# Moving three of 25 gathered columns per chunk of a graph convolution from GpSimd's indirect DMAs to single-column copies on ScalarE and VectorE

## The chip, the cores and the metric

The kernel runs on one core of one Trainium2 chip. The metric is the device time of one execution in microseconds (us). The core's engines are TensorE (PE in the profile, with its weight loads as PEld), VectorE (DVE), ScalarE (ACT), GpSimd (POOL) and SyncE (SP). SP, ACT and POOL also issue DMAs.

## The reference, cut to what matters

Two layers of a graph convolution with maximum aggregation, over 12,500 nodes of 96 features and 400,000 edges of 32 attributes. The edges are sorted by destination; `src` is random.

```python
def _egnn_conv(x, src, dst, edge_attr, W_msg, W_edge, W_root, b):
    msg = x[src] @ W_msg + edge_attr @ W_edge
    agg = jax.ops.segment_max(msg, dst, num_segments=x.shape[0])
    agg = jnp.where(jnp.isneginf(agg), 0.0, agg)
    return agg + x @ W_root + b
...
h = jnp.maximum(_layernorm(x, axis=-1), 0.0)
c1 = jax.nn.leaky_relu(_egnn_conv(h, src, dst, edge_attr, W1_msg, W1_edge, W1_root, b1))
c2 = jax.nn.leaky_relu(_egnn_conv(c1, src, dst, edge_attr, W2_msg, W2_edge, W2_root, b2))
return x + c2
```

## The kernel before, in words

**Stages.** A node stage (layer norm) writes `feat_t`, the features transposed (96 partitions, 12,500 columns of 4 bytes), and `msg_table`, the rows `x @ W_msg`, in HBM. Then come an edge stage, a node stage between the layers, a second edge stage, and a last node stage. The code counts the layers from 0: `layer == 0` is the first edge stage.

**An edge stage.** Each of the 128 partitions has 3,125 consecutive edges, worked in 125 chunks of T = 25 columns; a column is one edge of each partition, 128 edges. Three chunks are in flight (`RING = 3`): chunk k uses slot c = k mod 3, and each engine's loop body holds three chunks. The last chunk (124) has slot 1. For each chunk:

- SP (`ids_loads`, `attr_loads`, `edge_store`) loads `ids`, the source numbers of the chunk, and `picks`, the source numbers of one column, onto one partition; it loads the edge attributes and stores the result `run` of the chunk three before.
- POOL (`gather_edges`, L386) issues one indirect DMA for each of the first 24 columns: 128 rows of `msg_table`, found through `ids`, into `rows`.
- ACT (`edge_pass`) makes column 25 itself. `pick` (L699 to L706) loads 32 node numbers into 32 registers with one instruction (L702); then for each number a register instruction computes an address (L704) and a copy takes one column of `feat_t`, 96 partitions by 1 element, to `pick_t` (L705). ACT also copies the penalties `pen` (L721) and, between two halves of the picks, the transposed attributes from PSUM (L724 to L727).
- PE transposes the attributes (L520), and for each of seven groups of four columns adds into a PSUM bank: attributes times `W_edge` (L540), the gathered rows through an identity (L543), and `pick_t` times `W_msg` for column 25 (L548). It first waits for all gathers of the chunk.
- DVE runs the segmented maximum along the columns (L958, 25 instructions a chunk, each on the one before). In the first layer it also makes one-hot tables (L935, L938) for a histogram of `dst` that PE adds up (L507) and DVE accumulates (L964).

**Order.** Each engine runs its own instruction list in order, with semaphores between them. POOL may start a chunk when its `ids` are there and PE is done with `rows` of the chunk three before. After an edge stage, `mend_seams` waits for all stores of `run` and repairs the partitions' borders (L401, L405).

Of the kernel before, what the change touches and what calls it, by code (L numbers as in the profile page):

```python
# [20 lines left out]

# [6 lines left out]
F32 = mybir.dt.float32  # L28
BF16 = mybir.dt.bfloat16
I32 = mybir.dt.int32  # L30
ACT = mybir.ActivationFunctionType
AX = mybir.AxisListType

P = 128
N, D = 12500, 96
# [10 lines left out]
GT = 5  # L46
# [16 lines left out]
PICKED = 1  # L63
TG = T - PICKED
BATCH = 32
# [18 lines left out]

def freed_columns(g):
# [7 lines left out]
assert P * EPP == E and CHUNKS * T == EPP and LEFT > 0 and len(BANK_OF) == NQ and T % 4 == 1 and P % BATCH == 0  # L93


def build(nc, x, src, dst, edge_attr, w_msg, w_edge, w_root, bias, out):
    with ExitStack() as ctx:  # L97
# [12 lines left out]

        msg_table = [nc.dram_tensor(f"msg_table{l}", (N, D), F32).ap() for l in range(2)]
# [9 lines left out]
        src_columns = src.rearrange("(p k t) -> k t p", p=P, t=T)  # L121
# [4 lines left out]

        ident = sb("ident", [P, P])
# [19 lines left out]
        x_in = rows[0:NP, :, :].rearrange("p c n -> p (c n)")[:, 0:NR * GT * D].rearrange("p (b n) -> p b n", b=NR)  # L147
        node_in = sb("node_in", [P, NR, GT * D])
        msg_out = sb("msg_out", [NP, NR, GT * D])

        feat_t = sb("feat_t", [D + 1, N])
        feat_by_tile = feat_t[:, :].rearrange("d (p n) -> d n p", n=NODES)
        picks = sb("picks", [1, RING, PICKED * P], I32)
        pick_t = sb("pick_t", [D, RING, PICKED * P])
# [42 lines left out]
        ones_made = sem("ones_made")  # L197
        hot_made, hist_done, hist_added = sem("hot_made"), sem("hist_done"), sem("hist_added")
# [17 lines left out]
        class EdgePhase:  # L216

            def __init__(s, name):
                s.attr_loaded, s.ids_loaded = sems(name + "_attr_loaded", RING), sems(name + "_ids_loaded", RING)
                s.picks_loaded, s.picked = sems(name + "_picks_loaded", RING), sem(name + "_picked")  # L220
# [17 lines left out]

        def gathered_by(ph, last, c, t):


            return ph.last_gathered[t // 4] if last and c == LAST else ph.gathered[c]
# [10 lines left out]
        edges = [EdgePhase("edge0"), EdgePhase("edge1")]  # L253
# [5 lines left out]
        def _(sp):  # L259
# [16 lines left out]
            def ids_loads(ph, i, c):  # L276

                k = RING * i + c
                wait_slot(sp, ph.gathered[c], 16 * TG * i)
                sp.dma_start(ids[:, c, :], src_chunks[:, k, :]).then_inc(ph.ids_loaded[c], 16)  # L280

                wait_slot(sp, ph.picked, k - RING + 1)
                with nc.allow_non_contiguous_dma(reason="one column of src on one partition"):
                    sp.dma_start(picks[:, c, :].rearrange("o (a p) -> o a p", p=P),
                                 src_columns[bass.ds(k, 1), TG:T, :]).then_inc(ph.picks_loaded[c], 16)

# [42 lines left out]
            with sp.Fori(1, NSTEPS) as it:  # L329
                norm_loads(it)  # L330
            for c in range(RING):
                ids_loads(edges[0], 0, c)
# [12 lines left out]
        def _(pool):  # L345
# [28 lines left out]
            def gather_edges(ph, table, tables_stored):  # L374
# [4 lines left out]
                def step(i, slots=RING, last=False):  # L379
                    for c in range(slots):  # L380
                        pool.wait_ge(ph.ids_loaded[c], 16 * (i + 1))

                        wait_slot(pool, ph.msg_ready, NQ * (RING * (i - 1) + c + 1))
                        apart(pool)
                        for t in range(TG):
# [40 lines left out]

            gather_edges(edges[0], msg_table[0], norm.stored)
# [8 lines left out]
        def _(pe):  # L436
# [74 lines left out]
            def edge_pass(ph, layer):  # L511
                def step(i, slots=RING, last=False):
                    for c in range(slots):
                        k = RING * i + c

                        pe.wait_ge(ph.attr_loaded[c], 16 * (i + 1))
                        wait_slot(pe, ph.copied, 3 * k)
                        for g, (t, n) in enumerate(QUADS):
                            into = turn_a if g < 4 else turn_b
                            tr = pe.transpose(into[0:n * DE, (g % 4) * P:(g % 4 + 1) * P],  # L520
                                              attr[:, c, t * DE:(t + n) * DE], ident[:, :])
                            if g in (3, NQ - 1):
                                tr.then_inc(ph.turned, 1)
# [4 lines left out]
                        one_by_one = last and c == LAST  # L528
                        if not one_by_one:
                            pe.wait_ge(ph.gathered[c], 16 * TG * (i + 1))  # L530
                        for g, (t, n) in enumerate(QUADS):
                            if one_by_one and layer == 0 and g == HISTOGRAM_LAST:
                                histogram(k)
                            rest = max(0, min(n, TG - t))
# [7 lines left out]
                            if rest:  # L542
                                mm = pe.matmul(to[:, 0:rest * D], ident[:, :], rows[:, c, t * D:(t + rest) * D],  # L543
                                               start=False, stop=True)
                            for u in range(max(t, TG), t + n):
                                if u == TG:
                                    pe.wait_ge(ph.picked, k + 1)
                                mm = pe.matmul(to[:, (u - t) * D:(u - t + 1) * D],  # L548
                                               pick_t[:, c, (u - TG) * P:(u - TG + 1) * P], w_msgs[layer][:, :],
                                               start=False, stop=True)  # L550
                            mm.then_inc(ph.msg_ready, 1)

                step(0)
# [41 lines left out]
        def _(act):  # L595
            act.dma_start(w_msgs[0][:, :], w_msg[0]).then_inc(w_loaded, 16)

# [98 lines left out]

            ids_of = [act.alloc_register(f"pick{n}") for n in range(BATCH)]

            def pick(ph, c, first, last):  # L699

                for at in range(first, last, BATCH):
                    act.load(ids_of, picks[0:1, c, at:at + BATCH])  # L702
                    for n in range(BATCH):
                        node = act.snap(ids_of[n], min_val=0, max_val=N - 1)  # L704
                        ins = act.copy(pick_t[:, c, at + n:at + n + 1], feat_t[0:D, bass.ds(node, 1)])  # L705
                return ins  # L706

            def edge_pass(ph, turned, setup=None):
                def step(i, slots=RING):
                    for c in range(slots):  # L710
                        k = RING * i + c

                        wait_slot(act, ph.msg_ready, NQ * (k - RING + 1))
                        act.wait_ge(ph.picks_loaded[c], 16 * (i + 1))
                        apart(act)
                        pick(ph, c, 0, PICKED * P // 2)
                        if setup is not None and isinstance(k, int) and k == 0:
                            setup()
# [4 lines left out]
                        act.wait_ge(ph.turned, 2 * k + 1)  # L723
                        act.copy(attr_t[:, c, 0:4 * P], turn_a[:, 0:4 * P]).then_inc(ph.copied, 1)  # L724
                        act.wait_ge(ph.turned, 2 * k + 2)
                        act.copy(attr_t[:, c, 4 * P:(NQ - 1) * P], turn_b[:, 0:(NQ - 5) * P]).then_inc(ph.copied, 1)
                        act.copy(attr_t[0:DE, c, (NQ - 1) * P:NQ * P], turn_b[0:DE, (NQ - 5) * P:(NQ - 4) * P]  # L727
                                 ).then_inc(ph.copied, 1)
                        pick(ph, c, PICKED * P // 2, PICKED * P).then_inc(ph.picked, 1)

                act.wait_ge(turned, NT * NG)
                step(0)
                with act.Fori(1, FULL) as i:
                    step(i)
                step(FULL, LEFT)
# [13 lines left out]
        def _(dve):  # L749
# [124 lines left out]
            def prepare_edges():  # L874
                dve.memset(end_ids[:, :, :], ZERO)
# [48 lines left out]
            def edge_pass(ph, layer):  # L924
# [18 lines left out]
                def step(i, slots=RING, last=False):  # L943
                    for c in range(slots):
# [21 lines left out]

                step(0)
# [63 lines left out]
```

## Time and profile before

| | |
|---|---|
| median of 3 runs | 7892.48 us (7892.31 to 7897.89) |
| the profiled execution: its own time | 7905.36 us |
| its span, first to last instruction | 7903.6 us |
| busy share of the span | POOL 75%, ACT 47%, PE 45%, DVE 37%, PEld 29% |
| mean granted TensorE clock | 0.67 of full speed |
| DMA | 750.36 MB, mean 95 GB/s |

Times are of one profiled execution. A busy share counts the instructions that do work; register, branch and semaphore instructions and DMA issues of SP and ACT are not counted, so an engine with a low share can still be fully taken by its own instruction list.

### The profile page before, as it was taken

What the parts mean: (1) busy time and instruction counts of PE and PEld (TensorE: products, weight loads), DVE (VectorE), ACT (ScalarE), POOL (GpSimd) and SP (SyncE); (2) the same over time, 40 slices, a digit from 0 to 9 for tenths busy, and PEclk for the clock granted to TensorE, in tenths of its full rate; (3) what the DMA queues carried; (4) which work ended last, traced back from release to release, by engine and by line L of the source; (5) the groups of instructions that cost most, each with busy time, mean ns of one, the idle gap of its engine ahead of it and who ended that gap; (6) DMA issues with size and microseconds to landing.
All of it is one profiled execution on the core that took longest, in us unless ns stands there. A gap on an engine that the chain in (4) does not pass through costs nothing. (4 is left out here: it accounts for less than half of the span.)

```text
span 7903.6 us, 123956 instructions
## 1 busy us (share of the span) xinstructions
PE 3542.4 (45%) x12882; PEld 2268.6 (29%) x12882; DVE 2892.3 (37%) x7095; ACT 3685.2 (47%) x33142; POOL 5913.8 (75%) x6254
## 2 busy tenths in 40 slices
PE   5454444544445444444644344343433434343343
PEld 4333333333333333333532222222222222222223
DVE  5544444444444444444322222222222222222222
ACT  4444444444444444444344444444444444444441
POOL 6777777777777777777777777777777777777776
PEclk9666666666666666666666666666666666666665
DMA  3333333333333333333323333333333333333333
GB/s 106 96 99 92 97 93 97 96 94 98 93 97 92 97 99 93 97 92 97 85 81 97 92 98 92 96 92 97 99 92 96 92 97 96 93 98 92 96 90 103
DMA packets 359316, 750.36 MB, mean 95 GB/s; under 512 B 182440, under 2 KB 195196, under 8 KB 326716
## 3 DMA queue, kind: packets, MB, share of 16 engines
q0 software_dynamic: 198528, 305.34, 17.6%
q1 hardware_dynamic: 150448, 422.60, 15.3%
q10 hardware_dynamic: 9612, 16.35, 0.7%
q14 instruction: 714, 5.85, 0.2%
q8 instruction: 14, 0.23, 0.0%
HBM read 422.02 MB, written 321.80 MB: 94 GB/s over the span
## 5 line engine op out<-in xcount | busy, mean ns | idle before, releaser
L386 POOL DMA_INDIRECT rows<-msg_table,ids x6000 | 5686.0, 948 | 1855.4 <-issue 1842.0
L705 ACT COPY pick_t<-feat_t 96x1 f32 x32000 | 3310.9, 191 | 2171.5 <-issue 2171.5
L958 DVE SCALAR_TENSOR_TENSOR run<-run,pen,bank 128x96 f32<-128x96 f32 x6250 | 1968.2, 315 | 4737.7 <-PE bank L543 4383.5
L540 PE MATMUL bank<-w_blocks,attr_t 128*128 128x384 f32 (+1 forms) x3500 | 1691.8, 571 | 3305.0 <-DMA rows<-msg_table,ids 3223.3
L540 PEld LDWEIGHTS bank<-w_blocks,attr_t 128*128 128x128 f32 (+1 forms) x3500 | 768.9, 234 | 3950.3 <-issue 3522.6
L543 PE MATMUL bank<-rows,ident 128*128 128x384 f32 x3000 | 1457.9, 573 | 0.0
L724 ACT COPY attr_t<-turn_a 128x512 f32<-128x512 f32 x250 | 146.5, 586 | 1724.6 <-PE turn_a L520 1724.6
L543 PEld LDWEIGHTS bank<-rows,ident 128*128 128x128 f32 x3000 | 695.7, 232 | 556.6 <-issue 286.2
L507 PE MATMUL spare_bank<-hot 128*125 128x100 bf16 x3125 | 362.8, 308 | 885.2 <-DVE hot L938 885.2
L507 PEld LDWEIGHTS spare_bank<-hot 128*125 128x125 bf16 x3125 | 342.6, 228 | 921.1 <-DVE hot L938 920.7
L935 DVE TENSOR_TENSOR hot<-iota_bank,node_p 128x3125 bf16<-128x3125 f32 x125 | 426.6, 3413 | 10.4 <-issue 10.3
L938 DVE TENSOR_TENSOR hot<-iota_bank,node_j 128x2500 bf16<-128x2500 f32 x125 | 344.0, 2752 | 0.0
L418 POOL DMA_INDIRECT node_in<-run_rows,end_ids x200 | 193.5, 968 | 65.9 <-issue 54.3
L520 PE MATMUL turn_a<-ident,attr 128*128 128x128 f32 x1000 | 151.6, 273 | 1.1 <-ACT msg_out L648 0.7
L473 PE MATMUL bank<-w_root,feat_t 97*125 97x96 f32 x400 | 100.3, 436 | 78.4 <-DVE node_in L837 78.4
L520 PE MATMUL turn_b<-ident,attr 128*128 128x128 f32 x750 | 123.4, 274 | 0.0
L520 PEld LDWEIGHTS turn_a<-ident,attr 128*128 128x128 f32 x1000 | 118.8, 148 | 1.6 <-ACT msg_out L648 0.9
L473 PEld LDWEIGHTS bank<-w_root,feat_t 97*125 97x125 f32 x400 | 95.2, 325 | 82.8 <-DVE node_in L837 82.7
L548 PE MATMUL bank<-w_msg,pick_t 96*128 96x96 f32 x500 | 115.4, 312 | 0.0
L462 PE MATMUL bank<-w_msg,feat_t 96*125 96x96 f32 x400 | 98.8, 433 | 1.4 <-ACT feat_t L638 1.4
L837 DVE TENSOR_TENSOR node_in<-node_in,bank 125x480 f32<-125x480 f32 x40 | 26.2, 654 | 199.1 <-DMA node_in<-run_rows,end_ids 199.1
L462 PEld LDWEIGHTS bank<-w_msg,feat_t 96*125 96x125 f32 x400 | 95.6, 326 | 2.6 <-issue 2.1
(96 smaller groups left out, 751.2 us busy)
## 6 DMA issues: line engine op xcount, KB each, us to landing
run_rows<-run SPq DMA_DIRECT2D x248, 1200.0 KB, 4.5
attr<-in_edge_attr SPq DMA_DIRECT2D x250, 400.0 KB, 3.3
rows<-msg_table,ids POOLq DMA_INDIRECT x6000, 2.5
msg_table<-msg_out ACTq DMA_DIRECT2D x40, 234.4 KB
out<-msg_out ACTq DMA_DIRECT2D x20, 234.4 KB
rows<-in_x SPq DMA_DIRECT2D x20, 210.0 KB
msg_out<-in_x SPq DMA_DIRECT2D x20, 210.0 KB
ids<-in_src SPq DMA_DIRECT2D x250, 12.5 KB, 1.7
```

The costliest lines, as they stand in the source:

```text
L386: pool.indirect_dma_start(out=rows[:, c, t * D:(t + 1) * D], out_offset=None, in_=table, in_offset=bass.IndirectOffsetOnAxis(ap=ids[:, c, ...
L418: pool.indirect_dma_start(out=node_in[:, b, j * D:(j + 1) * D], out_offset=None, in_=run_rows, in_offset=bass.IndirectOffsetOnAxis(ap=end_ ...
L462: mm = pe.matmul(bank[b % 2][0:NP, j * D:(j + 1) * D], feat_by_tile[0:D, GT * q + j, :], w_msgs[layer][:, :], start=True, stop=True)
L473: mm = pe.matmul(to[0:NP, j * D:(j + 1) * D], feat_by_tile[:, GT * q + j, :], w_roots[layer][:, :], start=True, stop=True)
L507: mm = pe.matmul(spare_bank[0:NP, 0:NODES], hot_p[:, t, :], hot_j[:, t, :], start=(t == 0), stop=(t == T - 1))
L520: tr = pe.transpose(into[0:n * DE, (g % 4) * P:(g % 4 + 1) * P], attr[:, c, t * DE:(t + n) * DE], ident[:, :])
L540: pe.matmul(to, attr_t[0:n * DE, c, g * P:(g + 1) * P], w_blocks[layer][0:n * DE, 0:n * D], start=True, stop=False)
L543: mm = pe.matmul(to[:, 0:rest * D], ident[:, :], rows[:, c, t * D:(t + rest) * D], start=False, stop=True)
L705: ins = act.copy(pick_t[:, c, at + n:at + n + 1], feat_t[0:D, bass.ds(node, 1)])
L935: dve.tensor_tensor(hot_p, iota_bank[:, 0:NP].unsqueeze(1).to_broadcast([P, T, NP]), node_p[:, bass.ds(T * k, T)].unsqueeze(2).to_broadcas ...
L938: dve.tensor_tensor(hot_j, iota_bank[:, 0:NODES].unsqueeze(1).to_broadcast([P, T, NODES]), node_j[:, bass.ds(T * k, T)].unsqueeze(2).to_br ...
L958: dve.scalar_tensor_tensor(out=run[:, c, t * D:(t + 1) * D], in0=was, scalar=pen[:, c, t:t + 1], in1=bank[BANK_OF[g]][:, s * D:(s + 1) * D ...
```

## The change

POOL gathers 22 columns of each chunk, except that it gathers 23 in slot 2 of the first layer. The last two columns of every chunk are copied by ACT (`ACT_WORD`), and column 23 by DVE (`DVE_WORD`) wherever POOL gathers 22. That makes 2,791 gathers in the first layer and 2,750 in the second, for 3,000 each before.

The addresses come from the chip: at the start ACT loads all of `src` into the space of `rows`, DVE turns the last four columns of each chunk into byte addresses of `feat_t` (4 times the node number plus the place of `feat_t`, which is put at the start of SBUF so that every address has 16 bits), and SP writes them to `pick_words` in HBM, two to a 32-bit word. POOL waits for the addresses before its first gather, since they were made from the space of `rows`. SP then loads the two words of each partition for each chunk, after waits for ACT's and DVE's picks of the chunk three before.

`pick` serves both engines. ACT loads 8 words with one instruction, two batches ahead, and takes both halves of each word; DVE loads 32 words and takes the upper half. Register instructions are written in groups of six addresses, one group ahead of their copies. DVE's picks stand after the one-hots and before the first L958 of the chunk. ACT's attribute copies and PE's transposes are moved one chunk ahead (`attr_out`, `turn_attr`), so that ACT's picks of a chunk are one unbroken run. The DMA scratch space of GpSimd is set to 8,192 bytes for each partition.

```diff
+POOL_COLUMNS = [[22, 22, 23], [22, 22, 22]]
+WORDS = 2
+FROM = T - 2 * WORDS
+DVE_WORD, ACT_WORD = range(WORDS)
...
+def halves(tg, word):
+    return [h for h in range(2) if FROM + 2 * word + h >= tg]
...
+        def pick(engine, copy, c, word, which, size):
+            def loaded(at):
+                words = [engine.alloc_register(f"word{next(serial)}") for _ in range(size)]
+                engine.load(words, picks_by_word[0:1, c, word, at:at + size])
+                return words
...
+                        if h == 0:
+                            engine.reg_alu(address, w, REACH - 1, ALU.bitwise_and)
+                        else:
+                            engine.reg_alu(address, w, 16, ALU.logical_shift_right)
...
+            group = 6 // len(which)
+            ahead = 2 if size < 16 else 1
+            batches = [loaded(b * size) for b in range(ahead)]
+            groups = [(b, g) for b in range(P // size) for g in range(0, size, group)]
+            ready = unpacked(batches[0][0:group], 0)
+            for n, (b, g) in enumerate(groups):
...
+                if nb < len(batches):
+                    ready = unpacked(batches[nb][ng:ng + group], nb * size + ng)
+                for to, column in now:
+                    ins = copy(pick_t[:, c, to:to + 1], feat_bytes[:, bass.ds(column - feat_at, 4)].bitcast(F32))
+                if g + group >= size and (b + 1 + ahead) * size <= P:
+                    batches.append(loaded((b + ahead) * size))
...
@@ edge_pass of PE
+                        if not (last and c == LAST):
+                            turn_attr(*((i, c + 1) if c + 1 < RING else (i + 1, 0)))
...
+                            for u in range(max(t, tg), t + n):
+                                if u == max(tg, FROM + 2 * ACT_WORD):
+                                    pe.wait_ge(ph.picked_by_act, turns(ph.by_act, i, c))
+                                if u == tg and ph.by_dve[c]:
+                                    pe.wait_ge(ph.picked_by_dve, turns(ph.by_dve, i, c))
...
@@ edge_pass of ACT
+                        if ph.by_act[c]:
+                            wait_slot(act, ph.msg_ready, NQ * (k - RING + 1))
+                            act.wait_ge(ph.picks_loaded[c], 16 * (i + 1))
+                            apart(act)
+                            pick(act, act.copy, c, ACT_WORD, halves(ph.tg[c], ACT_WORD), 8).then_inc(ph.picked_by_act, 1)
+                        if not (last and c == LAST):
+                            attr_out(k + 1, (c + 1) % RING)
...
@@ prepare_edges of DVE
+                dve.wait_ge(src_loaded, 16)
+                dve.tensor_scalar(pick_addresses[:, :].rearrange("p (k t) -> p k t", t=2 * WORDS),
+                                  src_i.rearrange("p (k t) -> p k t", t=T)[:, :, FROM:T], 4.0, float(feat_at),
+                                  ALU.mult, ALU.add).then_inc(addresses_made, 1)
...
@@ edge_pass of DVE
+                            if t == 0 and ph.by_dve[c]:
+                                dve.wait_ge(ph.picks_loaded[c], 16 * (i + 1))
+                                apart(dve)
+                                which = halves(ph.tg[c], DVE_WORD)
+                                pick(dve, dve.tensor_copy, c, DVE_WORD, which, 32 // len(which)).then_inc(ph.picked_by_dve, 1)
...
+    nc = bacc.Bacc("TRN2", target_bir_lowering=False, num_devices=1, dynamic_dma_scratch_size=SCRATCH)
```

## Rows read from the trace of the kernel before

**Rows 1.** The page, part 5: line, engine, operation, count | busy us, mean ns | idle before.

```profile
L386 POOL DMA_INDIRECT rows<-msg_table,ids x6000 | 5686.0, 948 | 1855.4 <-issue 1842.0
L705 ACT COPY pick_t<-feat_t 96x1 f32 x32000 | 3310.9, 191 | 2171.5 <-issue 2171.5
L958 DVE SCALAR_TENSOR_TENSOR run<-run,pen,bank 128x96 f32<-128x96 f32 x6250 | 1968.2, 315 | 4737.7 <-PE bank L543 4383.5
```

**Rows 2.** Busy time in a stretch of each edge stage (x instructions).

```profile
1000.00:3800.00 2800.00, 1369.08 (x5608) 891.35 (x5606) 1315.67 (x2627) 1344.42 (x12288) 2117.31 (x2240) 0.67 0.34 95
4100.00:7700.00 3600.00, 1412.54 (x4197) 817.62 (x4196) 943.55 (x2997) 1732.21 (x15840) 2722.23 (x2880) 0.67 0.34 95
```

**Rows 3.** Waits: who waited for whom, total us, times, longest.

```profile
PE bank L540 <- DMA rows<-msg_table,ids: 3223.3, 248, 34.5
POOL rows L386 <- issue: 1842.0, 5999, 13.2
```

**Rows 4.** ScalarE's timeline within one chunk: start, us, what, count, idle before.

```profile
1035.69 0.38 ACT L726 COPY attr_t<-turn_b 128x256 f32<-128x256 f32 x1
1035.95 0.25 ACT L727 COPY attr_t<-turn_b 32x128 f32<-32x128 f32 x1
1037.78 3.27 ACT L705 COPY pick_t<-feat_t 96x1 f32 x32 [1.57 <-issue]
...
1046.19 0.29 ACT L705 COPY pick_t<-feat_t 96x1 f32 x2 [0.19 <-issue]
```

**Rows 5.** Single lines: ns minimum/median/maximum, first and last start (us).

```profile
L386 POOL DMA_INDIRECT rows<-msg_table,ids x6000: 940/947/4216, 81.0 to 7750.8; - x194
...
L702 ACTq TENSOR_LOAD <-picks x1000: 1938/1961/3443, 93.6 to 7740.6; - x167
...
L704 ACTq FUSED_REGOPS  x32000: 44/44/56, 95.8 to 7745.6; - x199
...
L667 ACTq FUSED_REGOPS  x3: 68/78/78, 25.1 to 51.6; - x3
...
L935 DVEq FUSED_REGOPS  x120: 64/64/71, 196.5 to 3768.9; - x120
```

**Rows 6.** Timeline, DVE's one-element instructions side by side.

```profile
109.19 0.15 DVE L901 CAST seam<-part_i 128x1 f32<-128x1 int32 x1
109.26 0.15 DVE L903 TENSOR_TENSOR seam<-edge_f 128x1 f32<-128x1 f32 x1
109.32 0.15 DVE L904 TENSOR_TENSOR seam<-edge_f 128x1 f32<-128x1 f32 x1
```

**Rows 7.** Timeline of the first gathers beside DVE's preparations.

```profile
88.18 1.83 DVE L884 CAST run<-run 128x3125 f32<-128x3125 int32 x1
88.69 2.13 POOL L386 DMA_INDIRECT rows<-msg_table,ids  x1 [0.30 <-issue]
...
96.96 3.40 DVE L890 TENSOR_REDUCE seam<-run 128x1 f32<-128x3125 f32 x1
98.16 0.95 POOL L386 DMA_INDIRECT rows<-msg_table,ids  x1 [0.30 <-issue]
...
110.28 0.95 POOL L386 DMA_INDIRECT rows<-msg_table,ids  x1 [0.30 <-issue]
...
110.80 0.15 DVE L915 CAST seam_ids<-seam 128x1 int32<-128x1 f32 x1
...
111.06 0.15 DVE L917 TENSOR_SCALAR seam<-seam 128x1 f32<-128x1 f32 x1
```

**Rows 8.** Timeline at the end of the first edge stage.

```profile
3843.38 0.95 POOL L386 DMA_INDIRECT rows<-msg_table,ids  x1 [0.31 <-issue]
...
3848.10 1.78 DVE L958 SCALAR_TENSOR_TENSOR run<-run,pen,bank 128x96 f32<-128x96 f32 x5 [2.31 <-PE bank L543]
...
3852.67 0.95 POOL L401 DMA_INDIRECT seam_rows<-run_rows,seam_ids  x1 [8.34 <-issue]
```

**Rows 9.** DMA issues: KB each, median us to landing.

```profile
picks<-in_src SPq DMA_DIRECT2D x250, 0.5 KB, 2.1
```

More of the change, by code:

```diff
@@ L82, in wait_slot, with turns @@
         engine.wait_ge(semaphore, count)
+def halves(tg, word):
+    return [h for h in range(2) if FROM + 2 * word + h >= tg]
+def turns(columns, i, c):
+    each = [int(n > 0) for n in columns]
+    return sum(each) * i + sum(each[:c + 1])
 def freed_columns(g):
@@ L237, in apart, with unpacked @@
             engine.sem_inc(waits_met, 1)
+        serial = itertools.count()
+        def pick(engine, copy, c, word, which, size):
[3 more added lines that the diff above has]
+                return words
+            def unpacked(words, at):
+                columns = []
+                for n, w in enumerate(words):
+                    for h in which:
+                        address = engine.alloc_register(f"address{next(serial)}")
+                        if h == 0:
+                            engine.reg_alu(address, w, REACH - 1, ALU.bitwise_and)
+                        else:
+                            engine.reg_alu(address, w, 16, ALU.logical_shift_right)
+                        column = engine.snap(address, donate=True, min_val=feat_at, max_val=feat_at + 4 * (N - 1),
+                                             guaranteed_mod_val=0, out_of_modulus=4)
+                        columns.append(((2 * word + h) * P + at + n, column))
+                return columns
+            group = 6 // len(which)
[4 more added lines that the diff above has]
+            for n, (b, g) in enumerate(groups):
+                now, ready = ready, None
+                nb, ng = groups[n + 1] if n + 1 < len(groups) else (P, 0)
+                if nb < len(batches):
[4 more added lines that the diff above has]
+                    batches.append(loaded((b + ahead) * size))
+                if ready is None and nb < P:
+                    ready = unpacked(batches[nb][ng:ng + group], nb * size + ng)
+            return ins
         def gathered_by(ph, last, c, t):
@@ L278, in ids_loads @@
                 k = RING * i + c
-                wait_slot(sp, ph.gathered[c], 16 * TG * i)
+                wait_slot(sp, ph.gathered[c], 16 * ph.tg[c] * i)
                 sp.dma_start(ids[:, c, :], src_chunks[:, k, :]).then_inc(ph.ids_loaded[c], 16)
[L282 to L285, printed above, removed]
+                if ph.by_act[c]:
+                    wait_slot(sp, ph.picked_by_act, turns(ph.by_act, i - 1, c))
+                    apart(sp)
+                if ph.by_dve[c]:
+                    wait_slot(sp, ph.picked_by_dve, turns(ph.by_dve, i - 1, c))
+                    apart(sp)
+                with nc.allow_non_contiguous_dma(reason="two words of a partition's row onto one partition"):
+                    sp.dma_start(picks[:, c, :].rearrange("o (p w) -> o p w", w=WORDS),
+                                 pick_words[:, bass.ds(WORDS * k, WORDS)]).then_inc(ph.picks_loaded[c], 16)
             def attr_loads(ph, i, c):
@@ L384, in step @@
                         apart(pool)
-                        for t in range(TG):
+                        for t in range(ph.tg[c]):
                             pool.indirect_dma_start(
@@ L543, in step @@
                                 mm = pe.matmul(to[:, 0:rest * D], ident[:, :], rows[:, c, t * D:(t + rest) * D],
[L544 to L547, printed above, removed]
+                                               start=False, stop=(t + n <= tg))
+                            for u in range(max(t, tg), t + n):
[3 more added lines that the diff above has]
+                                    pe.wait_ge(ph.picked_by_dve, turns(ph.by_dve, i, c))
                                 mm = pe.matmul(to[:, (u - t) * D:(u - t + 1) * D],
-                                               pick_t[:, c, (u - TG) * P:(u - TG + 1) * P], w_msgs[layer][:, :],
-                                               start=False, stop=True)
+                                               pick_t[:, c, (u - FROM) * P:(u - FROM + 1) * P], w_msgs[layer][:, :],
+                                               start=False, stop=(u == t + n - 1))
                             mm.then_inc(ph.msg_ready, 1)
+                turn_attr(0, 0)
                 step(0)
@@ L695, in fin_pass @@
                     step(it)
[L697 to L706, printed above, removed]
@@ L729, in step @@
-                        pick(ph, c, PICKED * P // 2, PICKED * P).then_inc(ph.picked, 1)
+                        if ph.by_act[c]:
+                            wait_slot(act, ph.msg_ready, NQ * (k - RING + 1))
+                            act.wait_ge(ph.picks_loaded[c], 16 * (i + 1))
[3 more added lines that the diff above has]
+                            attr_out(k + 1, (c + 1) % RING)
@@ L731, in edge_pass @@
                 act.wait_ge(turned, NT * NG)
+                if setup is not None:
+                    setup()
+                attr_out(0, 0)
                 step(0)
@@ L734, in edge_pass @@
                     step(i)
-                step(FULL, LEFT)
+                step(FULL, LEFT, last=True)
             norm_pass()
```

85 lines of the change are left out of this document (50 added, 35 removed).

## The prediction

> **What bounds the kernel now.** I read the costliest groups first. POOL's 6,000 gathers are busy for 5686.0 us and idle for 1855.4 us before them, almost all of it "issue" [rows 1]; together that is 95% of the span. In the waits, those 1842.0 us spread over 5,999 gathers, about 0.3 us before each, and no other engine or DMA stands behind them [rows 3]. So POOL runs gather after gather without waiting for anybody. The stretches give its rate: 2,240 gathers in 2,800 us and 2,880 in 3,600 us, 1.250 us each in both layers [rows 2]. A chunk of 24 costs 30.0 us. PE stands on the other side, waiting 248 times for gathered rows, 3223.3 us in all [rows 3]. POOL's gathers are the bound in both edge stages.
>
> From the same stretches I take what DVE has to do in a chunk: 1315.67 us in 2800/30 = 93.3 chunks is 14.1 us in the first layer, and 943.55 us in 120 chunks is 7.9 us in the second [rows 2]. ACT is the engine to read with care. Its busy share is 47%, but it is taken by its instruction list: 32 copies last 3.27 us, so they start (3.27 - 0.19)/31 = 0.099 us apart though each is 191 ns long [rows 1, 4]. Of these 99 ns the register instruction takes 44 [rows 5]; 55 remain for the copy. Ahead of each 32 stands a load of 32 registers, 1.961 us [rows 5], of which 1.57 us shows as idle after the attribute copies [rows 4]: the load ran under their end.
>
> **The change, part by part.**
>
> *Gathers.* 3,000 + 3,000 become 2,791 + 2,750, so 459 fall away at 1.250 us: 573.8 us, if POOL stays the bound. A chunk then costs POOL 22 x 1.250 = 27.5 us, and three chunks of the first layer (22 + 22 + 23) 83.75 us. The profiled execution of 7905.36 us would become 7331.6 us.
>
> *ACT's two columns.* 256 copies a chunk. If each keeps its 55 ns: 14.1 us. Register instructions: 16 batches of 8 words give 48 of them with up to six operations each. Three operations took 44 ns, and ACT's longest register instruction (L667) 78 [rows 5]; I take 90 for six: 4.3 us. Loads: 16 of 8 words. The trace has only loads of 32, at 1.961 us. In proportion to the words, one of 8 costs 0.49 us; if the price were all fixed, 1.961 us. I take 0.55, near the lower end, since a register instruction as a whole needs only 44 ns, so little of 1.961 us should be a start: 8.8 us. Waits and the list's part of `pen` and the attribute copies: 0.3 us, the copies themselves lying under the first loads as in [rows 4]. The sum is 27.5 us, exactly POOL's 27.5. It errs on the high side in one respect: the 55 ns of a copy still hold whatever the list spends on passing from a register instruction to a copy and back, and after the change only one in five copies has a register instruction beside it. So I let POOL stay the bound. The bounds are wide. From below, the engine itself: L727 starts 0.26 us after L726, which lasts 0.38, an overlap of about 0.11 [rows 4]; with 191 ns that leaves 80 ns a copy, 20.5 us, and with 1.2 us of other copies 21.7 us. From above, 256 x 0.099 + 16 x 1.961 = 56.7 us. What decides is the load: each 0.1 us on it is 1.6 us a chunk and 400 us in all. At 0.71 us ACT needs 30.0 us a chunk and nothing is won.
>
> *DVE's column.* 128 copies. Two one-element instructions of DVE start 66 ns apart [rows 6], which is the least: 8.4 us. DVE's register instruction of three operations takes 64 ns where ACT's takes 44 [rows 5], so its list is slower; 1.25 times ACT's 55 + 15 ns is 88 ns, 11.2 us. Its four loads of 32 cost 7.8 us at ACT's price, 9.8 at 1.25 times that. The column lies between 16.2 and 21.0 us; I take 19. In the second layer DVE then needs 7.9 + 19 = 26.9 us of POOL's 27.5; in three chunks of the first 3 x 14.1 + 2 x 19 = 80.3 of 83.75. Hidden, with little to spare. At 21.0 it is 28.9 (1.4 us over, 175 us in the layer) and 84.3 (0.5 over, some 20 us).
>
> *DVE beside POOL.* Nothing shows how a run of one-element copies sits with gathers. From below it costs nothing: the gather at 110.28 took its usual 0.95 us with one-element DVE instructions at 110.80 and 111.06 [rows 7]. From above, a gather that met DVE's 3,125-element cast took 2.13 us [rows 7], 1.18 us more, the rest of that cast; so DVE can hold POOL up, while the equally long reduction at 96.96 did not [rows 7]. If each copy held POOL for its 66 ns, a column would cost POOL 8.4 us. I take nothing, as the one-element rows are the nearest.
>
> The Trainium skill speaks against this part: "SBUF — State Buffer", section "SBUF: two separate sides", says that an fp32 copy between SBUF places on VectorE takes the port pair it shares with GpSimd and keeps GpSimd from writing descriptors. The skill's "VectorE: DVE Perf Modes", section "Mode 2×_2P — use both read ports for one tensor", says that this mode splits the outermost dimension that is longer than one, and a single element has none. By the first sentence alone the sum would be a loss; the gather of 0.95 us sides with the second.
>
> *Moved work.* `turn_attr` and `attr_out` go one chunk ahead. PE has the time: 1369.08 us busy in 2,800 [rows 2], and two more picked columns a chunk add little. PE's new waits for the picks stand in the sixth group of a chunk; behind them are two groups of that chunk and the next chunk's transposes, for which ACT waits. With three slots POOL is held only when PE falls two chunks behind, so a late pick costs nothing until an engine is slower on average. SP's waits for picks of three chunks before stand behind `ids`, so `ids` is issued before them; the words travel in 2.1 us as `picks` does today [rows 9]. Address making, its store and POOL's wait for it lie ahead of the first gather at 81.0 us [rows 5], under the node stage: nothing, and uncovered they would be one DMA round trip, twice, of some 2 us [rows 9]. The smaller scratch space: nothing, as POOL's rate shows no wait for DMAs today.
>
> *Ends.* Today the last column of the first layer is done at 3849.88, some 5.5 us after the last gather [rows 8], and POOL waits there. After the change DVE comes late: picks of the last chunk, then 25 columns of 0.315 us [rows 1] and, in the first layer, one-hots of 6.2 (14.1 less 7.9). By the numbers above that is some 15 us more in the first layer and 3 in the second; ACT adds to it if it has no slack. I take +15.
>
> Sum: 7905.36 - 573.8 + 15 = 7346.6 us for the profiled execution. The median of the runs stood 12.9 us below it, so 7334; I say **7335 us**.
>
> **The rivals.**
>
> *A. ACT or DVE becomes the bound, but less than before.* For it: the two sums of 27.5 and 26.9 against 27.5. With a load at 0.6 us ACT needs 28.3 us: 0.8 over in 125 chunks and 0.4 over the first layer's 27.9, 150 us, so about 7485. With DVE at its upper bound 195 us, about 7530; with a load at 0.65 (29.1 us a chunk), about 7680. Against it: the passing counted five times too often in the 55 ns. The Trainium skill, "DMA: Bandwidth & Descriptors", section "Latency and other measured facts", names a floor of about 600 ns for a register load; no row here shows one so short, and by it the estimate would be the 7485 just worked out.
>
> *B. Slower: a load of 8 words costs over 0.71 us.* Place: ACT's 16 loads a chunk. The point from which it decides is 30.0 us a chunk; at 0.8 us it is 31.5 us, and 250 x 31.5 = 7875 replaces 250 x 30.0 = 7500: 375 us more than before, about 8270. For it: loads stop the list, as the 1.57 us gap shows [rows 4], and one price out of 32 words can't be split. Against it: 44 ns for a whole register instruction.
>
> *C. Slower: DVE's copies hold POOL.* 84 + 125 = 209 columns at 8.4 us are 1756 us on top of the forecast: about 9090. Against it: the gather at 110.28.
>
> **How the numbers follow.** The forecast 0.55 (7300 to 7420, its own range); A 0.28 (7420 to 7870); B 0.13; C 0.04. A difference under 0.2% is about what a measurement of this kernel can't tell from none; A and B share some 0.03 of that. So faster 0.81, same 0.03, slower 0.16. A range that leaves out no more than 2 in 10 goes from 7300 to 7720: what is above is B, C and the dearest end of A.
>
> **What would show it.** Gathers 1.25 us apart with no releaser but issue, 22 to a 27.5 us chunk, and 5,541 of them, say that POOL is still the bound. A gap before the first gather of a chunk, put down to PE, says that ACT or DVE is. Register loads of 8 words near 0.5 us and copies under 70 ns apart would show ACT's sum right; gathers longer than 0.95 us during DVE's copies would show C. The prediction is wrong if a short load costs much more than its share of a long one.

## The result, and the profile after

The changed kernel takes 14105.66 us (median of 4 runs, 14104.74 to 14106.87), the kernel before 7892.40 us (median of 4, 7891.89 to 7897.89): 1.787 times as long, interval 1.784 to 1.790. The forecast of 7335 us was wrong, and so was its sign.

The first view is the page of the changed kernel: busy shares, the chain that ended last, and two of the costliest groups (busy us, mean ns | idle us before).

```profile
PE 4142.2 (29%) x13800; PEld 2775.6 (20%) x13800; DVE 4801.7 (34%) x33848; ACT 6694.0 (47%) x65142; POOL 5468.2 (39%) x5795
...
issue 44%; ACT 37%; ACTq 16%; PE 1%; POOL 1%; DVE 1%; DMA 1%; DVEq 0%; POOLq 0%; SPq 0%
...
L306 ACT COPY pick_t<-feat_t 96x1 f32 x64000 | 6356.7, 187 | 6976.0 <-issue 6793.9
L468 POOL DMA_INDIRECT rows<-msg_table,ids x5541 | 5239.8, 946 | 8238.8 <-PE bank L639 6482.5
```

No engine is busy for half of the span. POOL does what was forecast for it: 5,541 gathers of 946 ns (948 before, [rows 1]). But its idle time, nearly all "issue" before, now stands mostly behind PE. The waits (total us, times, longest) give the order in which the delay travels:

```profile
PE bank L629 <- DVE run L1057: 6912.0, 209, 39.1
ACT pick_t L306 <- issue: 6793.9, 3723, 6.7
POOL rows L468 <- PE bank L639: 6482.5, 238, 30.8
...
DVE run L1057 <- PE bank L639: 2011.3, 250, 34.2
PE bank L639 <- ACT pick_t L306: 1993.3, 247, 34.0
```

POOL waits once a chunk (238 times) for PE's last matmul of an earlier chunk, which waits for ScalarE's picked columns, and ScalarE's copies wait for almost nobody: "issue" is its own instruction list. The first line is a rival: PE waits longer still for VectorE, which has a new column too. VectorE's list needs less time a chunk than ScalarE's (at most 38.7 us for the column and 14.1 for the rest, against the 54.8 below), and experiment 5 takes the column away. So I read ScalarE's list as the bound. Its pace shows in the stretches (busy us and instructions of PE, weight loads, VectorE, ScalarE, POOL), which answer to [rows 2]:

```profile
1000.00:3800.00 2800.00, 849.35 (x3256) 573.88 (x3257) 1028.28 (x5781) 1351.43 (x13276) 1077.45 (x1143) 0.59 0.18 51
8000.00:13500.00 5500.00, 1463.66 (x3900) 924.05 (x3900) 1706.80 (x15374) 2657.76 (x26112) 2090.69 (x2216) 0.59 0.18 51
```

A chunk is 260 instructions on ScalarE (256 picks, `pen`, three attribute copies), so 13276/260 = 51.1 chunks in 2800 us and 100.4 in 5500: 54.8 us a chunk in both layers, where the sum had 27.5. Times 250 that is 13,700 us. What fills it is seen in the lines of the load and of the unpacking (ns minimum/median/maximum), beside [rows 5], and in ScalarE's timeline, beside [rows 4]:

```profile
L278 ACTq TENSOR_LOAD <-picks x4000: 1711/1723/3987, 121.9 to 13949.9; - x191
L278 DVEq TENSOR_LOAD <-picks x836: 7112/7119/9587, 122.8 to 13935.9; - x168
...
L287 ACTq ALU_OP  x32000: 38/38/49, 125.6 to 13953.7; - x199
...
L289 ACTq ALU_OP  x32000: 38/38/43, 125.7 to 13954.1; - x199
L289 DVEq FUSED_REGOPS  x5016: 107/244/321, 130.2 to 13945.2; - x193
```

```profile
5028.05 1.58 ACT L306 COPY pick_t<-feat_t 96x1 f32 x16 [1.86 <-issue]
5031.20 1.58 ACT L306 COPY pick_t<-feat_t 96x1 f32 x16 [1.56 <-issue]
```

A batch of 8 words, 16 copies, starts every 3.15 us. The load of 8 words is 1.723 us of it; 32 words cost 1.961 us before [rows 5]. On VectorE, 32 words cost 7.119 us. The remaining 1.43 us are 16 pairs of a register operation and a copy, 89 ns each; ScalarE's 64,000 register operations are single ones, where VectorE's are fused; why, no run shows.

16 x 3.15 = 50.4 us, and 4.4 us beside the batches, is the chunk.

**Two readings of the load.** *Theory 1*: a load is priced by the word, and the price depends on how the words lie. The change loads through `picks_by_word`, which takes every second word of the row: 1.723/8 = 0.215 us and 7.119/32 = 0.222 us a word, against 1.961/32 = 0.061 for the neighbouring words of before. *Theory 2*: on ScalarE a load has a nearly fixed price, 1.7 us for 8 words and 1.96 for 32, which was the upper bound of the forecast. VectorE's 7.1 us would then have another reason. A third possibility was that VectorE's part of the change slows ScalarE.

### The profile page after: what moved, and what is told of

It reads as the page before. It is cut to its first block, busy times and chain, and to the rows that moved or that the text cites. A ratio compares the mean times of both kernels' runs of the same rounds, so it can differ in the third digit from the quotient of the medians.

```text
span 14105.1 us, 225894 instructions
## 1 busy us (share of the span) xinstructions
PE 4142.2 (29%) x13800; PEld 2775.6 (20%) x13800; DVE 4801.7 (34%) x33848; ACT 6694.0 (47%) x65142; POOL 5468.2 (39%) x5795
## 4 chain that ended last, share of the span: by engine, by line
issue 44%; ACT 37%; ACTq 16%; PE 1%; POOL 1%; DVE 1%; DMA 1%; DVEq 0%; POOLq 0%; SPq 0%
ACT pick_t L306 35%; ACTq L278 8%; ACTq L287 4%; ACTq L289 4%; POOL node_in L500 1%; ACT attr_t L795 1%; ACT attr_t L797 0%; DMA node_in<-run_rows,end_ids 0%; PE bank L545 0%; PE bank L639 0%; ACT attr_t L798 0%; DVE run L1057 0%; ACT pen L806 0%; PE bank L629 0%; DVE node_in L929 0%
## 5 line engine op out<-in xcount | busy, mean ns | idle before, releaser
L306 ACT COPY pick_t<-feat_t 96x1 f32 x64000 | 6356.7, 187 | 6976.0 <-issue 6793.9
L468 POOL DMA_INDIRECT rows<-msg_table,ids x5541 | 5239.8, 946 | 8238.8 <-PE bank L639 6482.5
L306 DVE COPY pick_t<-feat_t 96x1 f32 x26752 | 1929.4, 141 | 6440.0 <-issue 6400.6
L629 PE MATMUL bank<-w_blocks,attr_t 128*128 128x384 f32 (+1 forms) x3500 | 1895.8, 634 | 6946.9 <-DVE run L1057 6912.0
L632 PE MATMUL bank<-rows,ident 128*128 128x384 f32 (+2 forms) x3000 | 1432.0, 566 | 0.0
L639 PE MATMUL bank<-w_msg,pick_t 96*128 96x96 f32 x1418 | 433.8, 403 | 1993.3 <-ACT pick_t L306 1993.3
L639 PEld LDWEIGHTS bank<-w_msg,pick_t 96*128 96x128 f32 x1418 | 331.4, 276 | 2090.1 <-ACT pick_t L306 2051.1
L602 PE MATMUL turn_a<-ident,attr 128*128 128x128 f32 x1000 | 255.3, 408 | 2.5 <-ACT attr_t L798 1.4
L602 PEld LDWEIGHTS turn_a<-ident,attr 128*128 128x128 f32 x1000 | 207.2, 233 | 3.9 <-issue 2.3
L602 PEld LDWEIGHTS turn_b<-ident,attr 128*128 128x128 f32 x750 | 139.0, 197 | 0.0
```

Of the source, the lines that this page charges most:

```text
L306: ins = copy(pick_t[:, c, to:to + 1], feat_bytes[:, bass.ds(column - feat_at, 4)].bitcast(F32))
L468: pool.indirect_dma_start(out=rows[:, c, t * D:(t + 1) * D], out_offset=None, in_=table, in_offset=bass.IndirectOffsetOnAxis(ap=ids[:, c, ...
L629: pe.matmul(to, attr_t[0:n * DE, c, g * P:(g + 1) * P], w_blocks[layer][0:n * DE, 0:n * D], start=True, stop=False)
L639: mm = pe.matmul(to[:, (u - t) * D:(u - t + 1) * D], pick_t[:, c, (u - FROM) * P:(u - FROM + 1) * P], w_msgs[layer][:, :], start=False, st ...
```

## The experiments

All are single runs beside the kernel before on the same chip (7895 to 7909 us in the first three sets, 7894 in the last), except where an interval stands; the sets did not all run on one chip, so runs of different sets compare to about 0.2%. "Plain addresses" means: three addresses a row, one 32-bit word each.

**1. Words of a column side by side (e1_contiguous).** Only the layout of `picks` changes; the DMA that fills it becomes two, one per column of words.

```
-picks_by_word = picks[:, :, :].rearrange("o c (p w) -> o c w p", w=WORDS)
+picks_by_word = picks[:, :, :].rearrange("o c (w p) -> o c w p", w=WORDS)
...
+for w in range(WORDS):
+    sp.dma_start(picks[:, c, w * P:(w + 1) * P].rearrange("o (p w) -> o p w", w=1),
+                 pick_words[:, bass.ds(WORDS * k + w, 1)]).then_inc(ph.picks_loaded[c], 16)
```

> Edit: the words of one column stand side by side in the row of `picks`, where after the change every second word belongs to the column; sizes of loads, unpacking and copies stay. A batch of 8 words on ScalarE lasts 3.15 us after the change, 1.72 of it the load, and a chunk takes 54.8 us (16 batches and 4.4 us beside them). Theory 1, a load is priced by the word, and dear only because its words stand apart (1.72 / 8 = 0.215 us, against 1.961 / 32 = 0.061 for words side by side before): the load falls to about 0.5 us, the chunk to 16 x 1.92 + 4.4 = 35.1 us, the time to about 9200 us, and VectorE's load of 32 from 7.1 to about 2 us. Theory 2, a load costs about 1.7 us whatever it brings: no change, about 14100 us.

Measured: 9284.76 us. The load's lines and ScalarE's timeline in it:

```profile
L278 ACTq TENSOR_LOAD <-picks x4000: 536/547/2107, 120.3 to 9127.4; - x191
L278 DVEq TENSOR_LOAD <-picks x836: 2097/2100/5002, 121.1 to 9115.9; - x168
```

```profile
5005.99 1.58 ACT L306 COPY pick_t<-feat_t 96x1 f32 x16 [0.40 <-issue]
5007.97 1.58 ACT L306 COPY pick_t<-feat_t 96x1 f32 x16 [0.40 <-issue]
```

The same number of words in the same number of loads, and each load is 1.723 - 0.547 = 1.18 us shorter; the batch falls from 3.15 to 1.98 us by the same amount, and the 1.43 us of copies and unpacking stay. Theory 1 holds, Theory 2 falls. 4,821 us of the loss are the layout. It is still slower than before: 1.98 us x 16 alone is 31.7 us a chunk.

**2. Sixteen words to a load, still two apart (e2_load16).**

```
-pick(act, act.copy, c, ACT_WORD, halves(ph.tg[c], ACT_WORD), 8).then_inc(ph.picked_by_act, 1)
+pick(act, act.copy, c, ACT_WORD, halves(ph.tg[c], ACT_WORD), 16).then_inc(ph.picked_by_act, 1)
```

> Edit: ScalarE loads 16 words at a time where it loads 8, still every second word. Theory 1 (by the word): the load doubles to 3.45 us, the same per word, and the time stays near 14100 us. Theory 2 (fixed price): the load stays at 1.7 us, a chunk is 8 x (1.73 + 2.84) + 4.4 = 41 us, about 10650 us.

With 16 words `pick` also loads one batch ahead in place of two, which does not bear on the price of the load.

Measured: 13787.97 us. The load doubled, at 0.211 us a word:

```profile
L278 ACTq TENSOR_LOAD <-picks x2000: 3367/3382/5917, 122.1 to 13627.3; - x182
```

**3. Plain addresses, side by side, loads of 32 and of 8 (e3_plain32, e4_plain8).** Nothing is unpacked any more, and a load stands right before its copies instead of two batches ahead; the columns are divided as in the change.

```
-WORDS = 2
+WORDS = 3
...
-pick_addresses = sb("pick_addresses", [P, CHUNKS * 2 * WORDS], U16)
+pick_addresses = sb("pick_addresses", [P, CHUNKS * WORDS], I32)
...
+for word in columns:
+    for at in range(0, P, size):
+        words = [engine.alloc_register(f"word{next(serial)}") for _ in range(size)]
+        engine.load(words, picks_by_word[0:1, c, word, at:at + size])
+        for n, w in enumerate(words):
+            column = engine.snap(w, ...)
+            ins = copy(pick_t[:, c, to:to + 1], feat_bytes[:, bass.ds(column - feat_at, 4)].bitcast(F32))
```

> Edit: one address to a word, so nothing is unpacked; words side by side; loads of 32 on both engines; the columns are split as in the change. Both theories give a load of about 1.96 us on ScalarE, 8 a chunk. If ScalarE goes on with queued copies while its list waits in a load, a chunk is about max(8 x 1.96 + 256 x 0.026, 256 x 0.08) + 2 = 24 us and POOL sets the time, 7300 to 7500 us. If the copies stand during a load, as before the change, a batch is 1.9 + 32 x (0.07 to 0.093) us, a chunk 35 to 41 us and the time 9100 to 10600 us.

> Edit: as the kernel with one address to a word and loads of 32, but with loads of 8 on both engines. Theory 1: a load of 8 words side by side is about 0.5 us; the time stays within some 5% of the kernel with loads of 32. Theory 2 (about 1.7 us whatever the words): 32 loads a chunk are 54 us and the time is over 16000 us. A fixed part between the two is read from the load itself.

Measured: 9270.89 us with loads of 32, 7601.81 us with loads of 8, the first version faster than before. The loads in the one and in the other, and the timeline of each:

```profile
L275 ACTq TENSOR_LOAD <-picks x2000: 1944/1965/4935, 120.8 to 9113.1; - x182
L275 DVEq TENSOR_LOAD <-picks x836: 2097/2103/4987, 121.7 to 9098.7; - x168
```

```profile
5001.58 3.06 ACT L280 COPY pick_t<-feat_t 96x1 f32 x32 [0.92 <-issue]
5005.57 3.06 ACT L280 COPY pick_t<-feat_t 96x1 f32 x32 [0.92 <-issue]
```

```profile
L275 ACTq TENSOR_LOAD <-picks x8000: 534/543/2375, 120.8 to 7448.9; - x196
```

```profile
5099.86 3.12 ACT L280 COPY pick_t<-feat_t 96x1 f32 x32
5103.19 10.75 ACT L280 COPY pick_t<-feat_t 96x1 f32 x112 [0.20 <-issue]
```

8, 16 and 32 neighbouring words cost 0.543, 1.019 (run e5 below) and 1.965 us: 0.059 us a word and 0.07 fixed. Per word the load of 32 is the cheaper one, and its kernel is 1,669 us slower. With nothing to unpack, the list runs ahead of the engine, and the engine works on queued copies during a load. Of a load of 1.965 us it covers 1.04 and stands 0.92; a load of 0.543 us disappears in most places (112 copies in a row). Without unpacking the copies also give ScalarE's own pace: (3.06 - 0.187)/31 = 93 ns. From e1 to e4, 1,683 us come back, by the missing unpacking and the hidden loads together.

**4. The same with loads of 16 on ScalarE (e5_act16).**

```
-pick(act, act.copy, c, picked(ph.tg[c], ACT_WORDS), 8).then_inc(ph.picked_by_act, 1)
+pick(act, act.copy, c, picked(ph.tg[c], ACT_WORDS), 16).then_inc(ph.picked_by_act, 1)
```

> Edit: as e4 (one address to a word, words side by side), with loads of 16 on ScalarE and 8 on VectorE. With loads of 32 ScalarE stood 0.92 us in a load of 1.96, so queued copies covered about 1.04 us. If it is the length of the list's stand against the queued copies that counts, a load of 16 (about 16 x 0.059 + 0.08 = 1.02 us) is just covered, 16 loads replace 32, and the time is 7450 to 7620 us. If the sum of load time alone counts, the list needs 16 x 1.02 + 6.7 = 23 us against 24.2 with loads of 8, hardly a difference, 7550 to 7610. If loads of 16 leave the engine idle by half of the 0.92 us, 16 x 0.45 = 7 us a chunk go on top, over 9000 us.

Measured: 7742.56 us, outside both of the narrow expectations. ScalarE's idle time before picks rose from 607.7 us to 723.9, in fewer but longer gaps:

```profile
L275 ACTq TENSOR_LOAD <-picks x4000: 1002/1019/3873, 120.3 to 7588.3; - x191
```

```profile
5016.31 4.70 ACT L280 COPY pick_t<-feat_t 96x1 f32 x48
5023.48 20.57 ACT L280 COPY pick_t<-feat_t 96x1 f32 x208 [2.47 <-issue]
```

A load of the usual 1.019 us is covered: 208 copies run without a gap. The long gaps come from single long loads. Of the 4,000 loads 246, about one a chunk, are more than 1 us over the median, at 2.1 to 3.9 us, and each of the 224 gaps over 1.8 us (537 us in all) follows one. In e4 295 of 8,000 loads are long, and they take 1.5 to 2.4 us. So the long load of a chunk costs more when it loads more words; why it is long stays open.

**5. The change without VectorE's column (e6_no_dve_column).** `POOL_COLUMNS` is 23 everywhere, in the change as it is.

> Edit: the change as it is, but POOL gathers 23 columns of every chunk, and VectorE loads and copies none. If ScalarE's list alone sets the time: 250 x 54.8 us as before, 14000 to 14150 us. If VectorE's loads of 7.1 us, or VectorE's copies beside POOL's gathers, have a share in the loss, the time falls by some hundred us or more, and POOL's gathers or ScalarE's loads get shorter.

Measured: 14085.92 us, 20 us less than the change. ScalarE's load stays at 1.717 us, POOL's gathers at 948 ns. PE's long wait for VectorE is gone, and it waits for ScalarE instead:

```profile
PE bank L639 <- ACT pick_t L306: 9479.1, 250, 45.5
```

VectorE's loads of 7.119 us, four to a column, cost nothing that matters while ScalarE's chunk is 54.8 us.

**6. Plain addresses, loads of 8, without VectorE's column (e7_plain8_no_dve).** The same edit of `POOL_COLUMNS` in e4.

> Edit: as e4, but POOL gathers 23 columns of every chunk and VectorE copies none. POOL needs 23 x 1.25 = 28.75 us a chunk. If ScalarE's chunk of 28.8 us in e4 is its own (24.7 us of copies, 1.4 of others, loads not covered), the time stays at 7600 to 7650 us. If ScalarE waited there for VectorE's late columns and for PE behind them, it frees ScalarE and POOL sets 250 x 28.75 + 400 = 7590 us with ScalarE idle longer; the two are told apart by ScalarE's waits, not by the time.

Measured: 7631.40 us. The waits turn: PE waits 2079.7 us for gathered rows, its largest wait before the change too [rows 3], and 1000.5 us for ScalarE, more than the 528.2 us in e4. POOL at 23 x 1.25 us and ScalarE are near a balance, and the time is within 0.4% of e4's. It doesn't tell whether VectorE held e4 back; the next runs do.

**7. Plain addresses, loads of 8, words three apart (e8_plain8_strided).** The counterpart to e1: the layout of the change put back into e4, with one DMA for the three words.

```
-picks_by_word = picks[:, :, :].rearrange("o c (w p) -> o c w p", w=WORDS)
+picks_by_word = picks[:, :, :].rearrange("o c (p w) -> o c w p", w=WORDS)
```

> Edit: as e4 (one address to a word, loads of 8), but the words of a column lie three apart in the row of `picks`, as in the change they lie two apart. Theory 1 (a load reads words that stand apart one by one, about 0.215 us each): the load is 1.72 us again, a batch 1.72 + 8 x 0.026 = 1.93 us, 32 batches and 4.4 us are 66 us a chunk and the time about 16900 us, worse than the change, which has two addresses to a word. If stride is not it and the repaired time of e4 comes from the missing unpacking alone: 7600 us.

Measured: 16957.03 us, against 16900 expected. The load's lines and the timeline of ScalarE:

```profile
L275 ACTq TENSOR_LOAD <-picks x8000: 1710/1717/4144, 121.3 to 16801.4; - x196
L275 DVEq TENSOR_LOAD <-picks x3344: 1827/1829/4149, 122.2 to 16773.9; - x197
```

```profile
5002.48 0.84 ACT L280 COPY pick_t<-feat_t 96x1 f32 x8 [1.09 <-issue]
5004.41 0.84 ACT L280 COPY pick_t<-feat_t 96x1 f32 x8 [1.10 <-issue]
```

Two apart or three apart, 8 words cost 1.72 us. A batch starts every 1.93 us: 1.717 for the load and 0.213 for 8 copies, so the list spends 27 ns on a copy. If a copy costs the list the same in the change, that splits its 1.43 us: 16 copies take 0.43 us of the list and 16 unpackings 1.00 us, 63 ns each. Packing two addresses into a word halves the loads, which is a gain (14106 against 16957 us) only while words are dear; at 0.061 us a word it is a loss, since each word saved takes two unpackings of 0.063 us.

**8. Part of ScalarE's first column moved to VectorE (e9_shared16, e10_shared32).** In e4, in chunks where VectorE has a column, it also copies the first 16 or 32 addresses of ScalarE's first column.

```
-pick(act, act.copy, c, picked(ph.tg[c], ACT_WORDS), 8).then_inc(ph.picked_by_act, 1)
+pick(act, act.copy, c, [(1, EXTRA if ph.by_dve[c] else 0, P), (2, 0, P)], 8).then_inc(ph.picked_by_act, 1)
...
-pick(dve, dve.tensor_copy, c, picked(ph.tg[c], DVE_WORDS), 8).then_inc(ph.picked_by_dve, 1)
+pick(dve, dve.tensor_copy, c, [(0, 0, P), (1, 0, EXTRA)], 8).then_inc(ph.picked_by_dve, 1)
```

> Edit: as e4, but in the chunks in which VectorE has a column it also copies 16 of the 128 addresses of ScalarE's first column. In e4 ScalarE set the time with 28.8 us a chunk against POOL's 27.5; 16 copies at 97 ns and two loads are 1.5 to 2 us less. Theory that ScalarE alone holds e4 back: about 7350 to 7480 us. Rival, that VectorE's column and PE behind it hold it: 7600 us or more, as VectorE gets 1.8 us more in each of these chunks.

> Edit: as e9, with 32 addresses moved to VectorE: ScalarE 224 copies, about 25.5 us a chunk, VectorE 160 copies, 3.5 us more than in e4, 25.4 us a chunk in the second layer. Theory that ScalarE alone holds e4 back: POOL's floor, 7330 to 7450 us. Rival, VectorE: 7600 us or more, above e9.

Measured: 7397.33 us with 16 (0.9353 of before, 0.9337 to 0.9368), 7752.04 us with 32 (0.9802, 0.9785 to 0.9818). ScalarE did hold e4: 16 copies fewer bring 204 us. With 32 the bound changes sides: the chain runs through VectorE for 53%. My sum of 25.4 us for VectorE was too low; POOL's 2,026 gathers in 2,700 us of the second layer are 29.3 us a chunk. VectorE's own list fills that: in this stretch its maxima wait 12.9 us for PE in all. Its timeline (window 4990 to 5100) shows what the sum left out:

```profile
5020.10 8.80 DVE L1030 SCALAR_TENSOR_TENSOR run<-run,pen,bank 128x96 f32<-128x96 f32 x25
5029.52 0.57 DVE L283 COPY pick_t<-feat_t 96x1 f32 x8 [0.63 <-issue]
5031.25 0.57 DVE L283 COPY pick_t<-feat_t 96x1 f32 x8 [1.15 <-issue]
5033.10 0.57 DVE L283 COPY pick_t<-feat_t 96x1 f32 x8 [1.28 <-issue]
5033.98 0.57 DVE L283 COPY pick_t<-feat_t 96x1 f32 x8 [0.30 <-issue]
...
5062.15 0.57 DVE L283 COPY pick_t<-feat_t 96x1 f32 x8 [4.44 <-issue]
```

The 25 maxima of a chunk take 8.8 us, where their busy time gave 7.9; some batches take 1.7 to 1.9 us, where most take 0.87; and every third chunk starts behind a gap of 4.4 us.

**9. Loads of 16 words on VectorE (e11_shared16_dve16, e12_shared32_dve16).** The size in VectorE's call above, 8 to 16.

> Edit: as e9, with loads of 16 words on VectorE where e9 has 8. In e9 VectorE's batch of 8 copies takes 0.87 us, 0.59 of it the load, and the chain runs through VectorE for 48%. 9 loads of about 1.06 us and 144 copies at 35 to 66 ns are 14.6 to 19 us a chunk against 15.7. If the copies hide no part of the load, as the 0.30 us of idle time between batches in e9 suggest they hide half of it, a longer load is hidden less and the time rises to 7400 to 7600 us; if only the sum of list time counts, it falls to 7340 to 7390 us.

> Edit: as e10, with loads of 16 words on VectorE. VectorE set the time of e10 (7752 us). By the sum of list time VectorE gains about 1.2 us a chunk in the chunks in which it copies, 7550 to 7700 us; if longer loads are hidden less, 7750 us or more.

Measured: 7349.77 us for e11 (0.9311 of before, 0.9295 to 0.9326), 7594.39 us for e12. Both lie where the sum of list time alone put them. In e11 VectorE's batch of 16 takes 1.62 us against 2 x 0.87. The page and a stretch of the second layer of e11:

```profile
POOL 52%; issue 24%; DVE 11%; PE 8%; DMA 2%; DVEq 1%; ACT 1%; POOLq 0%; ACTq 0%; SPq 0%
...
L442 POOL DMA_INDIRECT rows<-msg_table,ids x5541 | 5241.2, 946 | 1715.4 <-issue 1684.9
```

```profile
4300.00:7000.00 2700.00, 1169.88 (x3829) 725.99 (x3830) 1711.66 (x16621) 2393.76 (x23985) 2040.81 (x2164) 0.69 0.36 101
```

POOL is the bound again: 2,164 gathers in 2,700 us are 1.248 us each, 22 of them 27.4 us, and POOL waits for almost nothing but its own issue. So POOL's 22 columns a chunk can be had, with one address to a word, another layout and 16 of ScalarE's 256 copies given to VectorE, at 7349.77 us, 0.2% above the forecast for the change.

## Why the prediction was wrong, step by step

*Gathers: right.* 5,541 of them, and 1.25 us apart where nothing stops POOL (e11). What failed is the condition, "if POOL stays the bound".

*ACT's two columns: the step that failed*, and in it first the term "loads: 16 of 8 words", taken at 0.55 us. The split into a small start and a price per word was right (0.547 us in e1); what it was applied to was not. The row of before is a load of neighbouring words, and the change loads every second word, which its `rearrange` says in plain sight. For words that stand apart no row existed; the price is 0.215 us each. The Trainium skill, "Runtime: NRT & Kernel Launch", section "Instruction fetch mechanics", gives register loads about 200 ns per register even in bulk; the page's loads come from HBM, where `picks` lies in SBUF. The runs agree for words that stand apart (211 to 229 ns) and disagree for neighbours (61 ns).

The other terms of the step, for a chunk:

| term | forecast | measured |
|---|---|---|
| 16 loads | 8.8 us | 16 x 1.723 = 27.6 us |
| unpacking | 48 register instructions x 0.090 = 4.3 us | 256 single operations x 0.063 = 16.1 us |
| 256 copies, in the list | 14.1 us | 256 x 0.027 = 6.9 us |
| beside the batches | 0.3 us | 4.4 us |
| sum | 27.5 us | 55.0 us (54.8 from the stretches) |

Of the 4.4 us beside the batches, put at 0.3, some 1.6 us are one long load a chunk (245 of 4,000 take 2.8 to 4.0 us in place of 1.723); the rest was not taken apart. The unpacking was costed as fused instructions, as VectorE has them, and ScalarE got none. The copy's 55 ns came from taking the 44 ns of a register instruction off 99 ns. With no register instruction beside them copies still start 93 ns apart (e3; the lower bound had 80): what was read as the list's pace was for the most part the engine's. Without the error on the load, the other terms would still have made the change slower than before, by 17.6% (e1).

*Rival B* named the place and the condition, a load over 0.71 us, and gave it 0.13. Its price of 0.8 us was far off; its rule, 400 us for each 0.1 us, gives 7335 + 400 x 11.7 = 12,015 us for 1.723 us, and unpacking, copies and the rest the other 2,100. The upper bound of 56.7 us for ScalarE was almost met, but by another mechanism than the fixed price from which it was made.

*DVE's column: 19 us forecast, 38.7 us in the change* in four batches, by the same error; it was hidden behind ScalarE (e6). The 7.9 us of maxima to which the forecast added the 19 were too little as well: at the 8.8 us of e10 the sum is 27.8 us, over POOL's 27.5. VectorE's timeline in the change shows the batches 9.7 us apart:

```profile
4972.17 2.33 DVE L306 COPY pick_t<-feat_t 96x1 f32 x32 [7.35 <-issue]
4981.83 2.33 DVE L306 COPY pick_t<-feat_t 96x1 f32 x32 [7.34 <-issue]
```

*DVE beside POOL: right*, 946 ns a gather; the 1,045 gathers in the change with three or more of VectorE's copies starting inside them have the same median, 944 ns, as the 4,410 with none. The sentence on the locked port in the Trainium skill's "SBUF — State Buffer", section "SBUF: two separate sides", finds no support in these one-element copies. *The floor of about 600 ns* from the Trainium skill's "DMA: Bandwidth & Descriptors", section "Latency and other measured facts", is near the 0.543 us of 8 neighbouring words, which lie below it. Since 0.07 us fixed and 0.059 a word fit all three sizes, fewer words may cost less still; no run loads fewer than 8.

*Moved work and ends:* e11, which has both, ends 0.2% above the forecast, so they were not badly off. The moved work was put at nothing; the first gather starts at 88.3 us in the change and at 84.7 in e11, against 81.0 before. The ends were not measured singly.

## What to carry to other kernels

Before the price of an instruction is taken from a row of the old profile, compare its operand with the new one in layout as well as in size: here a `rearrange` on the source of a register load cost 4,821 us. Where an engine works from an instruction list, sum the list and the engine separately; an operation that leaves the list free lets the engine run through a stop in it, so that short loads in between can be hidden and long ones can't. And price the work that a compression adds against what it saves: unpacking an address cost as much as loading a word for it alone.

## What the runs showed of the hardware

- A register load on ScalarE costs 0.07 us and 0.059 us for each neighbouring word, and 0.21 to 0.22 us for each word when they lie two or three apart; on VectorE 8 neighbouring words cost 0.594 us and 32 cost 2.103, 0.063 for each word more, and words that lie apart 0.22 to 0.23 each.
- ScalarE, with nothing but copies in its list, goes on for 1.04 us while the list stands in a load; its one-column copies, 187 ns long, start 93 ns apart.
- About one register load a chunk takes much longer than the rest: 3.46 us in the median, where the usual load of 16 words takes 1.019 (e5).
- Single register operations, 38 ns in the records, took 63 ns of ScalarE's list each, if a copy takes the 27 ns of e8.
- A copy of one column on VectorE, 141 ns long, did not lengthen POOL's gathers (median 944 ns with and without such copies in them).
